# Four layers of a graph network on one core: two edge-attention layers with another order of steps, more score banks and a wider ring

**Trace summary.** One profiled execution on the slowest core, in us unless ns is written; L12 is line 12 of the kernel. 1 busy time (PEld: TensorE's weight loads), 2 busy tenths in 40 slices (PEclk: granted clock), 3 DMA queues, 4 the chain that ended last, 5 costly groups with the idle time before them and its releaser, 6 DMA issues. The chain is left out here.

```text
span 7766.1 us, 126354 instructions
## 1 busy us (share of the span) xinstructions
PE 4874.0 (63%) x25890; PEld 3139.6 (40%) x25891; DVE 4598.6 (59%) x11835; ACT 3400.3 (44%) x10561; POOL 4865.1 (63%) x5473
## 2 busy tenths in 40 slices
PE   2000025555578888878888855556555688888887
PEld 1000015444456666656666633333333233333334
DVE  7333324343365555555555567777777788888885
ACT  1000014444422222222222237776776588778884
POOL 5777777777747777547777636555552655555550
PEclk9555556666689999989999969898898799999999
DMA  6111124444446666446666423333231322222220
GB/s 227 51 32 32 32 80 144 146 146 146 137 138 180 178 178 180 135 125 179 179 178 180 139 61 95 85 85 85 82 87 47 81 75 76 75 75 75 76 75 16
DMA packets 439741, 853.45 MB, mean 110 GB/s; under 512 B 114818, under 2 KB 174758, under 8 KB 438342
## 3 DMA queue, kind: packets, MB, share of 16 engines
q0 software_dynamic: 184768, 416.45, 20.0%
q1 hardware_dynamic: 250566, 418.57, 17.2%
q10 hardware_dynamic: 4032, 15.08, 0.5%
HBM read 704.40 MB, written 145.25 MB: 109 GB/s over the span
## 5 line engine op out<-in xcount | busy, mean ns | idle before, releaser
L1751 POOL DMA_INDIRECT rows<-t_both,src x1664 | 1614.8, 970 | 1015.5 <-ACT wr L1841 591.6
L625 POOL DMA_INDIRECT rows<-t_mlp,src x1664 | 1577.7, 948 | 721.7 <-issue 390.3
L2044 DVE TENSOR_REDUCE tmax<-vb 128x4 f32<-128x1024 f32 x832 | 1016.1, 1221 | 419.9 <-PE vb L1922 286.8
L926 ACT ACTIVATE h<-hs 128x512 f32<-128x512 f32 x832 | 524.9, 631 | 1571.8 <-DVE hs L993 1391.3
L993 DVE TENSOR_TENSOR hs<-pp,rows 128x512 f32<-128x512 f32 x832 | 574.7, 691 | 976.7 <-DMA rows<-t_mlp,src 926.4
L1841 ACT ACTIVATE wr<-rows,w 128x128 f32<-128x128 f32 x3328 | 994.9, 400 | 0.4 <-ACT w L1826 0.4
L1921 PE MATMUL vb<-masked,away 128*128 128x512 bf16 x1664 | 689.3, 414 | 465.6 <-DVE tmax L2044 307.1
L1899 PE MATMUL pa<-wr,oh 128*128 128x512 f32 x1664 | 890.1, 652 | 104.1 <-ACT wr L1841 103.1
L517 POOL DMA_INDIRECT sorted_records<-rec,idx x782 | 762.7, 975 | 305.8 <-issue 237.9
L625 POOL DMA_INDIRECT rows<-t_rel,hw x832 | 786.9, 946 | 260.3 <-issue 229.0
L937 PE MATMUL pa<-h,oh 128*128 128x257 f32 x3328 | 883.8, 389 | 5.2 <-ACT h L926 5.2
(11 more groups left out here) (307 smaller groups left out, 7241.8 us busy)
## 6 DMA issues: line engine op xcount, KB each, us to landing
oht<-turned_onehots SPq DMA_DIRECT2D x416, 256.0 KB, 2.9
at<-attr_t SPq DMA_DIRECT2D x416, 156.0 KB
oh<-onehots SPq DMA_DIRECT2D x208, 256.0 KB, 2.8
at<-attr_t SPq DMA_DIRECT2D x416, 78.0 KB
onehots<-oh SPq DMA_DIRECT2D x104, 256.0 KB, 2.1
turned_onehots<-oht SPq DMA_DIRECT2D x104, 256.0 KB, 2.1
rows<-t_mlp,src POOLq DMA_INDIRECT x1664
rows<-t_both,src POOLq DMA_INDIRECT x1664, 2.6
```

Source lines behind the costliest of these rows:

```text
L625: pool.indirect_dma_start(out=self.rows[:, slot // GU, 2 * (slot % GU) + t, :], out_offset=None, in_=self.table, in_offset=bass.IndirectOf ...
L1751: pool.indirect_dma_start(out=rows[:, g % RING, 2 * v + t, :], out_offset=None, in_=table, in_offset=bass.IndirectOffsetOnAxis(ap=k["src"] ...
L2044: dve.tensor_reduce(tmax[:, v, :], vb[:].rearrange("p t (h e) -> p h t e", h=HEADS), AX.XY, ALU.max).then_inc(s_red.sem, 1)
```

**Old kernel.**

- time, median of 3 runs: 7765.03 us (7764.24 to 7776.04)
- the profiled execution: 7767.85 us, its span 7766.1 us
- TensorE matmul busy: 4874.0 us (63%)
- VectorE busy: 4598.6 us (59%)
- ScalarE busy: 3400.3 us (44%)
- GpSimd busy: 4865.1 us (63%)
- score reductions (`tmax`, 832 of 1221 ns): 1016.1 us busy, 419.9 us idle before them
- from the first to the last of these: 4606.3 to 7609.9 us of the span

**Reference program.**

```python
# narrow: xw = (xn @ W_gat) in 4 heads of 32; wide: Wh = h @ W[h], 4 heads of 128
e = leaky_relu(a_s[src] + a_d[dst], 0.2)
m = segment_max(e, dst, num_segments=n)
e = exp(e - m[dst])
denom = segment_sum(e, dst, num_segments=n)
alpha = e / denom[dst]
agg = segment_sum(xw[src] * alpha[:, :, None], dst, num_segments=n)
```

**Change tried.**

- The ring and the loop body of the wide layer hold 8 groups in place of 4.
- The narrow layer has two pairs of score banks (`NVB = 2`); the wide one keeps one pair.
- VectorE loads the block numbers of a group's four units once and holds them in registers over the loop body (`held`); before, every step loaded those of up to three groups.
- The slots move. TensorE: `turn` from 3 to 1, `values` from 1 to 2 (behind the third fill), `agg` one slot later, its last unit in the next step. ScalarE: scores are copied and the weights made at slot 0 (the weights now one step later), the spread at slot 2, and unit v's products at slot v. VectorE: exponents from 2 to 3, `add` two slots later, `rescale` one slot later.
- `meta`, a tile that only the first layers use, is freed before the attention layers.

```diff
-    RING = 4 if wide else 8
+    RING = 8
     LOOP = RING
+    SPLIT = RING
+    NVB = 1 if wide else 2
-        vb = ctx.enter_context(nc.psum_tensor(unique("vb"), [P, 2, 512], F32))
+        vb = ctx.enter_context(nc.psum_tensor(unique("vb"), [P, 2 * NVB, 512], F32))
...
 # gpsimd
-                    if wide and v == 0 and g >= RING:
-                        split(g - RING)
+                    if wide and v == 0 and g >= SPLIT:
+                        split(g - SPLIT)
...
 # scalar
                     for v in range(GU):
-                        if before >= 2 and v < GU - 1:
-                            products(g - 2, r - 2, v + 1, before == 2)
+                        if v == 0 and after >= 1:
+                            copy_scores(g + 1, r + 1, i, before < 1)
+                        if v == 0 and before >= 2:
+                            weights(g - 2, r - 2, before <= 3)
                         if v == 1 and before >= 1 and after >= -1:
                             onehots(g - 1, r - 1, i, before <= 2)
                         if v == 2 and after >= 1:
-                            copy_scores(g + 1, r + 1, i, before < 1)
-                        if v == 3:
-                            if before >= 1 and after >= -1:
-                                weights(g - 1, r - 1, before <= 2)
-                            if after >= 1:
-                                spreads(g + 1, r + 1, before < 1)
-                            if before >= 1 and after >= -1:
-                                products(g - 1, r - 1, 0, before == 1)
+                            spreads(g + 1, r + 1, before < 1)
+                        if before >= 2:
+                            products(g - 2, r - 2, v, before == 2)
...
 # tensor
-                            if not (before == 0 and v == 0):
-                                pe.wait_ge(s_red.sem, s_red.at(u))
+                            if not (before == 0 and v < NVB):
+                                pe.wait_ge(s_red.sem, s_red.at(u - NVB + 1))
                             for t in range(2):
-                                o, j = vb[:, t, :], 2 * v + t
+                                o, j = vb[:, 2 * (v % NVB) + t, :], 2 * v + t
...
-                        if v == 1 and before >= 1 and after >= -1:
+                        if v == 2 and before >= 1 and after >= -1:
                             values(g - 1, r - 1, i, before == 1)
-                        if v == 3 and after >= 1:
+                        if v == 1 and after >= 1:
                             turn(g + 1, r + 1, False)
-                        if before >= 2:
-                            agg(g - 2, r - 2, i, v, before == 2)
+                        if v >= 1 and before >= 2:
+                            agg(g - 2, r - 2, i, v - 1, before == 2)
+                        if v == 0 and before >= 3:
+                            agg(g - 3, r - 3, i, GU - 1, before == 3)
...
 # vector
+                held = {}
                 def step(g, r, i, before, after):
-                    back, own = min(before, 2), after >= 0
-                    count = GU * (back + own) if after >= -1 else GU
-                    blocks = blocks_at(4 * (g - back), count)
+                    own = after >= 0
+                    if r == 0:
+                        held.clear()
+                        back = min(4 * before, 10)
+                        for at, b in enumerate(blocks_at(4 * g - back, back + GU)):
+                            held[at - back] = b
+                    elif own:
+                        for v, b in enumerate(blocks_at(4 * g, GU)):
+                            held[4 * r + v] = b
...
-                        if v == 0 and before > 2:
-                            rescale(g - 2, r - 2, blocks[0])
                         if v == 1 and after >= 1:
                             no_own(g + 1, r + 1, i, before < 1)
-                        if v == 2 and before >= 1 and after >= -1:
+                        if v == 3 and before >= 1 and after >= -1:
                             exponents(g - 1, r - 1, i, before == 1)
-                        if before >= 2:
-                            add(g - 2, v, blocks[v], before == 2)
+                        if v < 2 and before >= 3:
+                            add(g - 3, v + 2, held[at - 10], before == 3)
+                        if v == 1 and before >= 3:
+                            rescale(g - 2, r - 2, held[at - 9])
+                        if v >= 2 and before >= 2:
+                            add(g - 2, v - 2, held[at - 10], before == 2)
```

More of the change, by code:

```diff
@@ L1557, in layer_messages @@
         ht = k["ht"]
+        k["meta"] = f32(ctx, nc, "meta", [P, TILES])
         w1 = f32(ctx, nc, "w1", [P, 2, MH])
@@ L1755, in _ @@
                 if wide:
-                    for g in range(GROUPS - RING, GROUPS):
+                    for g in range(GROUPS - SPLIT, GROUPS):
                         split(g)
@@ L1932, in _ @@
                     step(GROUPS + x, LOOP + x, GROUPS // LOOP - 1, GROUPS, -1 - x)
+                agg(GROUPS - 1, LOOP - 1, GROUPS // LOOP - 1, GU - 1, False)
             @block.vector
@@ L2040, in step @@
                     for v in range(GU):
-                        u = 4 * g + v
+                        u, at = 4 * g + v, 4 * r + v
                         if own:
                             dve.wait_ge(s_bank.sem, s_bank.at(u + 1))
-                            dve.tensor_reduce(tmax[:, v, :], vb[:].rearrange("p t (h e) -> p h t e", h=HEADS), AX.XY, ALU.max).then_inc(s_red.sem, 1)
+                            dve.tensor_reduce(tmax[:, v, :], vb[:, 2 * (v % NVB):2 * (v % NVB) + 2, :].rearrange("p t (h e) -> p h t e", h=HEADS),
+                                              AX.XY, ALU.max).then_inc(s_red.sem, 1)
@@ L2045, in step @@
                         if v == 0 and before >= 1 and after >= -1:
-                            merge(u - 1, GU - 1, blocks[GU * back - 1], False)
-                            snapshot(g - 1, r - 1, blocks[GU * (back - 1):GU * back])
+                            merge(u - 1, GU - 1, held[at - 1], False)
+                            snapshot(g - 1, r - 1, [held[at - 4 + j] for j in range(GU)])
                         if v >= 1 and own:
-                            merge(u - 1, v - 1, blocks[GU * back + v - 1], before == 0 and v == 1)
@@ L2050, in step @@
-                        if v == 0 and before > 2:
-                            rescale(g - 2, r - 2, blocks[0])
+                            merge(u - 1, v - 1, held[at - 1], before == 0 and v == 1)
                         if v == 1 and after >= 1:
                             no_own(g + 1, r + 1, i, before < 1)
-                        if v == 2 and before >= 1 and after >= -1:
+                        if v == 3 and before >= 1 and after >= -1:
                             exponents(g - 1, r - 1, i, before == 1)
-                        if before >= 2:
-                            add(g - 2, v, blocks[v], before == 2)
+                        if v < 2 and before >= 3:
+                            add(g - 3, v + 2, held[at - 10], before == 3)
@@ L2060, in _ @@
                     step(GROUPS + x, LOOP + x, GROUPS // LOOP - 1, GROUPS, -1 - x)
+                for v in (2, 3):
+                    add(GROUPS - 1, v, held[4 * LOOP - 4 + v], False)
         if skip is not None:
@@ L2266, in build @@
              "iota_i": i32(ctx, nc, "iota_i", [P, UNITS]), "bmap": i32(ctx, nc, "bmap", [1, LAGS, UNITS + 8]),
-             "meta": f32(ctx, nc, "meta", [P, TILES]), "src": i32(ctx, nc, "src", [P, TILES]),
+             "src": i32(ctx, nc, "src", [P, TILES]),
              "ident16": bf16(ctx, nc, "ident16", [P, P]),
```

**Outcome.** The edit saved 0.65% of the run time.

The changed kernel takes 7713.41 us (median of 6 runs, 7705.48 to 7737.82) where the one before takes 7765.11 us (6 runs, 7760.78 to 7776.04): a ratio of 0.9935, interval 0.9919 to 0.9950. It is 52 us faster, not 305, and lies above the forecast range.

A forecast was written before the change was run, and what follows sets the result against it. No narrow-layer engine was taken as full: a relay ended last, then VectorE's 10.0 us would hold; wide TensorE was nearly full. 7765 - 180 - 78 - 40 = 7467 us, with small gaps 7460, range 7360 to 7590.

The forecast's parts named there:

- Narrow groups: Narrow layer: a second pair of score banks removes most of VectorE's 2.0 us wait; group 13.3 to about 11.6 us, 180 us saved.
- Ordinary wide groups: Wide layer: the new order, aggregation a slot later, wins only about 0.4 us a group, 40 us, TensorE being nearly full.
- Loop edges: Wide layer: an edge costs 6.4 us per body; bodies of eight groups halve the edges, 78 us saved.
- twelve loaded registers: VectorE's block registers per group go from twelve to four; the reduction behind waits 0.39 us for TensorE, so little gain.
- The deeper ring: GpSimd's gather ring made deeper: said to help little, since gathers are not what ends the waits.
- slower side: Wide edges cost more, weights' split delays TensorE 2 us a group, narrow groups 12.9 us: about 7860 us; chance of slower 0.04.

**Why the prediction was wrong.**

The forecast was 7460 us, in a range of 7360 to 7590, from three savings: 180 us in narrow groups, 78 us from halving the wide layer's loop edges, 40 us in ordinary wide groups. The kernel took 7713 us. The main cause is in the wide layer: in the new order VectorE adds a unit's sums one slot after TensorE made them and no longer in the same slot, TensorE waits for a free bank, and the groups came out longer and not shorter; with the wide add alone put back into the same slot the kernel took 96 us less. The rest are losses at the loop edges of both layers and at the start of the wide one. "Inside" below means groups away from a loop's edge; an edge's cost is what a run of eight groups takes beyond eight such groups.

- **Narrow groups: right inside a body, too large as a term.** It was said that the wait for the one pair of score banks goes and that a group falls by 1.7 us. Inside a body it fell from 13.08 to 11.36 us. But the term of 180 us took this from a mean with the loop edges in it, and that mean fell only from 13.3 to 12.3 us: the layer gained 103 us, since its edges grew (below). The second pair of banks carries most of it: with one pair and all else changed, the group takes 12.51 us and the kernel 97 us more.
- **Ordinary wide groups: wrong in sign, and the largest miss.** The step was that the new order can win about 0.4 us a group because TensorE is nearly full. The group grew, from 13.70 to 14.10 us. The aggregation was moved one slot later, but VectorE's add two; TensorE has two banks for its sums and must wait until an add has emptied one. These waits came to 120.8 us in 800 us (2.3 us a group) where there had been none, and VectorE then waited for the next scores in turn. With the wide add alone put one slot earlier, both waits are gone, the group takes 13.24 us and the kernel 7633.87 us, 96 us less. This is the main cause of the missing gain: without the lag the change is worth about 0.5 us a wide group, near the 0.4 us that were forecast, and the lag costs 0.9 us. How much of the 0.5 us is the order and how much the loading of four block numbers a group in place of twelve was not separated.
- **Loop edges: rightly per edge, but over-sized, and the load at the head was put at nothing.** The step took an edge's cost to be per edge and twelve loaded registers to be hidden, so that fewer would give little and never cost anything. It priced a wide edge at 6.4 us against one group of 13.52 us; against the mean inside, 13.70 us, it is 5.0 us, so halving the edges was worth 65 us at most. An edge costs a jump of about 3.1 us, as the idle time with and without a jump shows (6.33 and 3.25 us). The Trainium skill says in "Runtime: NRT & Kernel Launch", Instruction fetch mechanics, that a taken branch whose target is no longer in the fetch window stalls until it is fetched. The 3.1 us would fit such a stall, but no run here moved the code or shortened the body, so what the jump's time consists of is not shown. But the change also put a load of fourteen block numbers at the head of every body, and that load costs 3.2 us: made twice, it added 3.2 us at each edge and 73 us to the kernel. The price is not in the number of registers: sixteen numbers that begin at a multiple of four entries cost 2.1 us less than these fourteen, which begin two entries off one, and make the kernel 64 us faster than the changed one. Whether the beginning or the count of fourteen makes the load dear was not separated. So eight wide groups spend 7.9 us at their edge and not half of 10.0, and the narrow ones 7.9 where they had spent 2.0, which gave back some 12 x 5.9 = 71 us of the narrow gain. The dear load is only a part of that: with the load of sixteen a narrow edge still takes 6.0 us. Before, the first reduction of an ordinary narrow group waited 1.2 us for scores anyway, now it is idle for 0.25 us, so more of the jump is felt; this part is read from the traces and was not tested.
- **The deeper ring: said to help little; what rode with it hurt.** The prediction did see the split of the weights behind the gathers, but as 2 us a group on its slower side. It is paid once, at the start: GpSimd issues 64 gathers at 1.26 us before the first split (the third of them took 11.96 us, in the kernel before as well), and TensorE stands 34.3 us. With the split four groups behind, the third group takes 14.7 us and not 48.9; the kernel's gain was 22 us, with overlapping intervals. The ring of eight itself was not put back alone.
- **The sum of the slower side.** The forecast's way to a slower kernel had 2 us lost on each of 104 wide groups, 0.4 us won on each of 104 narrow ones and no gain at the edges. That gives about 7930 us and not the 7860 us that were written.

The ledger of the miss, from the two traces: wide groups 40 us that did not come and about 42 us lost (0.4 us x 104 groups), the start 34 us, narrow edges 71 us, wide edges 78 forecast and about 13 x 2.1 = 27 gained, 51 short. Together 238 of the 253 us between forecast and result; the rest is open.

**What to carry to other kernels.**

When a pipeline's steps are shifted, count for every double buffer how many slots lie between its filling and its emptying: moving the producer by one and the consumer by two used up the second bank, at 0.9 us a group, though no engine's work had changed. It cost that in the wide layer, where TensorE was busy for 169 of 200 us before; in the narrow one, with 117 of 200, TensorE waited 321.4 us in 800 for the same adds and the groups still got shorter. What stands ahead of the first pass of a ring is paid once, here 34.3 us of the 40 us that 32 more gathers take, so the distance of a step that rides in the gather's queue should not grow with the ring. And a load of registers at a step's head is not free: look at the idle time with no releaser at the entry of a loop, where no jump adds to it.

**What the runs showed of the hardware.**

A load of fourteen registers from SBUF that begins off a multiple of four 32-bit entries held VectorE for 3.2 us, while sixteen that begin on one held it about 2.1 us less, near 1.1 us. The Trainium skill gives about 200 ns a register for a register load, even in bulk ("Runtime: NRT & Kernel Launch", Instruction fetch mechanics); the numbers here lie in SBUF. The load of fourteen came to 3.2 / 14 = 0.23 us a register, near to that, but the load of sixteen to about 1.1 / 16 = 0.07 us (an estimate from the two differences), so here the measurement decides. Only the beginnings 0 and 2 of 4 were run, and the one that was off a multiple of four only with a count of fourteen, so which of the two makes the load dear is open. Loading fourteen in every step cost 4.5 us a group over the whole kernel (810 us over the 182 groups that gained such a load), 1.3 us more than the load alone. Some of that is longer waits of VectorE for scores, about 2 us a group in the wide layer; the rest stays open. A loop's jump left VectorE idle for about 3.1 us more at the head of a narrow body (6.33 us with it, 3.25 us without).
